# One-head attention levels of an eight-core convolution kernel: sums under the maximum, logarithms in the shift, wide scores

## The chip, the cores and the metric

The kernel runs on the eight cores of one Trainium2 chip, one image per core, with no exchange between cores. The metric is the device time of the slowest core in microseconds. A core has TensorE (PE in the profile; its weight loads are PEld), VectorE (DVE), ScalarE (ACT), GpSimd (POOL) and SyncE (SP), each of which works through its own list of instructions in order; semaphores tie them together. PSUM, where TensorE writes, is used here as four pairs of banks, A to D.

## The reference, cut to what matters

Four layers are applied in turn to x of 8 x 128 x 24 x 24. The first is a small bilinear layer and the second a four-head attention with group norm. The third and fourth have the one-head attentions that the change touches:

```python
# third layer: x is 128 x 576 per image, q and k have 16 channels
energy = einsum('bmi,bmj->bij', q, k)
wmat = softmax(energy, axis=-1)
x = alpha[0] * einsum('bcj,bij->bci', v, wmat) + x
# fourth layer
xs = bn_relu(conv2d(x, w_sam, 1), ...)            # 3x3
m = softmax(einsum('bcs,bct->bst', scale * q, scale * k))   # scale = 16 ** -0.25
xs = gamma_sam * einsum('bst,bct->bcs', m, v) + xs
xc = bn_relu(conv2d(x, w_cam, 1), ...)            # 3x3, then channel attention "cam"
return conv2d(concatenate([xs, xc], axis=1), w_out, 1)
```

## The kernel before, in words

The program calls the one-head attention of the third layer level 2 and that of the fourth level 3. The image's 576 points are cut into five chunks (`CHUNKS`: four of 128 and one of 64). High accuracy in the scores comes from splitting q and k in a rounded (`hi`) and a remainder (`lo`) part, stacked in `q_stack1` and `k_stack1` (`stack`, L917). The three-by-three convolutions are split in the same way: one (`conv 0`, for w_sam, `direct`) as 54 products in two parts of the image (`PARTS`), the others (`conv 1` for w_cam, `conv 2` for w_out) by Winograd's scheme with 36 and 72 products. Winograd's inputs are formed by VectorE and GpSimd (`wino_inputs`), rounded by ScalarE (`round_inputs`), and their remainders are taken by VectorE (the "low" entries of `WINO_STEPS`). The taps are combined by GpSimd (`wino_middle`, `wino_lows`) and partly rounded by ScalarE (`round_taps`).

`_late_order` (L152) holds the order of all steps behind the four-head attention. Each engine runs over the same list and issues what belongs to it, so the list is each engine's program order; GpSimd's part is written out by hand at L580 and following. `_plan` gives every PSUM use its pair of banks, in the order of use; `take` waits until the pair is free, `wait_full` and `wait_drained` wait for its products or its readers.

For a chunk c of queries a level does this. `max1` (TensorE) computes its scores against all 576 keys; VectorE's `top1` takes the negated maximum of a row. `row1` turns the 128 maxima into a row by a product with the identity, ScalarE copies the row behind the query stack, and `scores1` computes the scores transposed, keys on partitions, in five products of 128 columns, with the maximum subtracted by one extra row. ScalarE's `exps1` takes the exponentials into `probs1`. `weighted1` multiplies five blocks of them, as weights, by the values with a column of ones, 129 columns; `normalise1` (VectorE) takes the reciprocal of the sum in the last column and scales; `transposed` (`yT`) turns the result back to channels on partitions, and `attended` adds the residual. The chunks follow each other, with the steps of neighbouring chunks interleaved. In level 3, pieces of `conv 1` stand between them. `FILL` adds products of no use that keep TensorE going while it waits.

Between the levels stand `conv 0`, the Relu of its two parts on ScalarE (`relu`), the query/key products `qk 3 0` and `qk 3 1`, one for each part, and the first of `conv 1`. Behind level 3 come the channel attention (`ycT`, `gram`, `PcT`, `cam_out`) and `conv 2`.

GpSimd's hand-written part before:

```python
wino_middle(0)
wino_lows(0)
wino_middle(1)
wino_inputs(0)
pool.wait_ge(wino_in_lo[0][WINO[-1]], 1)
wino_lows(1)
```

Of the kernel before, what the change touches and what calls it, by code (L numbers as in the profile page):

```python
# [66 lines left out]
SH1, SZ1, SL1 = 4 * MID, 96, 97  # L67
# [4 lines left out]
RESIDUAL = [(0, 16, 2), (16, H, NC - 1)]  # L72

PARTS = [(0, 13), (13, H)]
# [9 lines left out]
FILL = {"load": 9, "max": 1, "stats": 6, "hn": 8, "row1": {(3, 0): 2},  # L84
        "st1": {(2, 0): 2, (2, 1): 2, (3, 0): 2}}
# [65 lines left out]

def _late_order():  # L152

    mx, row, st, pv, yT = ({n: [(kind, n, c) for c in range(NC)] for n in (2, 3)}
                           for kind in ("max1", "row1", "st1", "pv1", "yT"))
    conv = lambda which, n: ("conv", which, n)
    m, r, s, p, y = mx[2], row[2], st[2], pv[2], yT[2]
    order = [m[0], m[1], ("vT1", 2, 0), ("vT1", 2, 1), r[0], s[0], m[2], r[1], s[1], m[3], r[2], p[0], s[2], m[4], r[3],  # L160
             p[1], s[3], r[4], p[2], s[4], y[0], y[1], y[2], p[3], p[4], conv(0, 6), y[3], y[4],
             conv(0, PRODUCTS - 6 + 15), ("qk", 3, 0), conv(0, PRODUCTS - 15), conv(1, 8), ("qk", 3, 1), ("vT1", 3, 0),
             ("vT1", 3, 1), conv(1, 8)]
    m, r, s, p, y = mx[3], row[3], st[3], pv[3], yT[3]
    order += [m[0], conv(1, 2), m[1], r[0], s[0], m[2], conv(1, 4), r[1], conv(1, 4), s[1], m[3], p[0],
              r[2], conv(1, 4), s[2], m[4], p[1], r[3], conv(1, 6), s[3], p[2], r[4], y[0], y[1], s[4], p[3], ("ycT",),
              p[4], y[2], y[3], y[4], ("gram",),
              conv(2, 12), ("PcT",), conv(2, 6), ("cam_out",), conv(2, 2 * WINO_ALL - 18)]
    return order


def _plan():
# [14 lines left out]
    counts = {"qk": (1, 1), "vT1": (1, 2), "max1": (1, 1), "row1": (2, 3), "pv1": (NC, NC), "yT": (NC, len(RESIDUAL)),  # L187
              "ycT": (1, 2), "gram": (1, 1), "PcT": (1, 1), "cam_out": (2, 2)}
    pairs = {("qk", 3, 0): "A", ("qk", 3, 1): "B", ("vT1", 2): "C", ("vT1", 3): "D", ("max1", 3, 1): "D", "max1": "A",
             "row1": "B", "pv1": "D", "yT": "A", "ycT": "B", "gram": "B", "PcT": "B", "cam_out": "B"}  # L190
    turns = iter("DABACABCAB")
    for s in _late_order():
        use = s if s[0] in ("qk", "max1", "row1") else s[:2]
        if use in begun or s[0] == "st1":
            continue
# [22 lines left out]
def program(nc, x, weights, conv_w, out):  # L218
    with ExitStack() as ctx:
# [177 lines left out]
        def pv_tile(n, c):  # L397

            return uses["pv1", n].ap[0:CHUNKS[c][1], c % 2, 0:C + 1]
# [673 lines left out]
        def _(pe):  # L1073
# [305 lines left out]
            def weighted1(n, c):  # L1379
# [7 lines left out]
                if c >= 2:  # L1387
                    wait_drained(pe, ("pv1", n), c - 1)
# [92 lines left out]
```

## Time and profile before

| | |
|---|---|
| Median of 3 runs | 112.11 us (112.05 to 113.47) |
| Profiled execution | 113.15 us |
| Its span, slowest core (6) | 111.3 us, 2071 instructions |
| Spans of the eight cores | 109.7 to 111.3 us |
| TensorE / weight loads | 103.7 us (93%) / 79.5 us (71%) |
| VectorE / ScalarE / GpSimd | 70.7 (63%) / 55.7 (50%) / 57.3 us (51%) |

The span runs from the first to the last instruction; the execution's time also has what lies around it. A line of L1077 is the helper `one`, through which most single products of TensorE go, so these are told apart by their tiles. In the tiles' names the buffer numbers are left out: `q_stack`, `k_stack`, `nrm` and `vT` can be the buffers of the one-head levels, and `probs` is one large area whose later users are `probs1`, the images `xs`, `xc`, `y` and Winograd's whole inputs.

### The profile page before, as it was taken

Reading aid. Unit: us, or ns where it says so; the run is one execution under the profiler, and the core shown is the slowest. Engines: PE = TensorE matmul, PEld = TensorE weight load, DVE = VectorE, ACT = ScalarE, POOL = GpSimd, SP = SyncE. Lnnn points to the kernel's source line nnn. Section 1 sums busy time; section 2 is a strip of 40 time slices with the busy share of each in tenths; the row PEclk is TensorE's granted clock in tenths of the full one; section 3 lists DMA queues with packets and bytes.
Section 4 is the critical chain, followed back from the end, with each engine's and each line's share of the span. In section 5 each row is a group of like instructions: output and inputs, shape, how many; then the busy total and the mean of one; then the engine's idle time right before and its main releaser. Section 6 shows DMA issues by size and latency. Waiting matters only on the chain.

```text
span 111.3 us, 2071 instructions; the slowest of 8 cores (109.7 to 111.3 us)
## 1 busy us (share of the span) xinstructions
PE 103.7 (93%) x735; PEld 79.5 (71%) x735; DVE 70.7 (63%) x167; ACT 55.7 (50%) x116; POOL 57.3 (51%) x61
## 2 busy tenths in 40 slices
PE   6995999799989999999999999999999999999990
PEld 2554654567766555557769889999779988689980
DVE  6572256699989753657856366916774531989951
ACT  4196531999898887005365460234543365050510
POOL 8980002099995066208999932400599991424200
PEclk9999589999999999999999999999999999999998
DMA  2789991035400000000000000000000000000002
GB/s 77 170 145 299 308 285 46 9 91 121 106 3 0 0 6 0 0 0 0 6 0 0 0 0 6 3 0 0 0 0 6 0 0 0 0 0 6 3 0 106
DMA packets 3226, 5.01 MB, mean 45 GB/s; under 512 B 1424, under 2 KB 2064, under 8 KB 3216
## 3 DMA queue, kind: packets, MB, share of 16 engines
q1 hardware_dynamic: 2928, 4.57, 15.1%
q10 hardware_dynamic: 288, 0.31, 1.4%
q8 instruction: 6, 0.10, 0.3%
q14 instruction: 4, 0.03, 0.1%
HBM read 3.70 MB, written 0.29 MB: 36 GB/s over the span
## 4 chain that ended last, share of the span: by engine, by line
PE 82%; ACT 6%; DMA 4%; DVE 2%; issue 2%; ACTq 0%; DVEq 0%
PE ps_D L1391 11%; PE ps_B L1077 10%; PE ps_C L1330 9%; PE ps_A L1077 8%; PE ps_C L1307 7%; PE ps_C L1077 7%; PE ps_D L1077 6%; PE ps_D L1330 4%; DMA wts<-weights 4%; PE ps_C L1233 3%; PE ps_B L1233 2%; PE ps_D L1136 2%; PE ps_C L1251 1%; PE ps_A L1398 1%; PE ps_B L1413 1%
## 5 line engine op out<-in xcount | busy, mean ns | idle before, releaser
L1391 PE MATMUL ps_D<-vT,probs 128*128 128x129 f32 (+1 forms) x100 | 13.2, 278 | 0.0
L1391 PEld LDWEIGHTS ps_D<-vT,probs 128*128 128x128 f32 (+1 forms) x100 | 11.8, 180 | 0.5 <-issue 0.2
L567 POOL TENSOR_TENSOR wino_l<-conv_f,wino_h 128x384 fp32r<-128x384 f32 x6 | 6.0, 1006 | 8.8 <-DVE k_stack L980 8.5
L738 ACT ACTIVATE q_stack<-probs 128x312 fp32r<-128x312 f32 x8 | 3.7, 461 | 12.4 <-DVE probs L433 12.3
L933 DVE TENSOR_REDUCE nrm<-ps_A 128x1 fp32r<-128x576 f32 (+1 forms) x7 | 5.3, 755 | 4.5 <-PE ps_A L1077 4.5
L529 POOL TENSOR_TENSOR q_stack<-pair_sums,qk_parts 32x576 fp32r<-32x576 f32 x4 | 5.6, 1404 | 4.9 <-ACT pair_sums L657 4.6
L1077 PE MATMUL ps_B<-q_stack,k_stack 97*128 97x128 f32 (+5 forms) x50 | 7.8, 277 | 0.0
L459 POOL TENSOR_TENSOR pair_sums<-probs 128x576 f32<-128x576 f32 x3 | 4.7, 1572 | 5.8 <-ACT probs L684 5.7
L1077 PEld LDWEIGHTS ps_B<-q_stack,k_stack 97*128 97x128 f32 (+3 forms) x50 | 6.0, 177 | 1.4 <-ACT q_stack L701 1.0
L707 ACT ACTIVATE probs<-ps_B 128x512 f32<-128x512 f32 (+1 forms) x8 | 4.3, 539 | 5.3 <-PE ps_B L1077 5.3
L939 DVE RECIPROCAL rec<-ps_D 128x1 f32<-128x1 f32 (+1 forms) x10 | 1.7, 166 | 7.8 <-PE ps_D L1391 7.8
L1077 PE MATMUL ps_A<-ones 128*128 128x512 bf16 x15 | 5.5, 536 | 1.1 <-DVE minus_half L812 1.1
L557 POOL TENSOR_TENSOR wino_h<-pair_sums,conv_f 128x384 fp32r<-128x384 f32 x6 | 6.1, 1011 | 0.2
L459 DVE TENSOR_TENSOR pair_sums<-probs 128x576 f32<-128x576 f32 x5 | 3.7, 771 | 3.7 <-ACT probs L684 3.7
L558 POOL TENSOR_TENSOR pair_sums<-pair_sums,conv_f 128x384 f32<-128x384 f32 x6 | 6.0, 1002 | 0.0
L567 POOL TENSOR_TENSOR wino_l<-pair_sums,wino_h 128x384 fp32r<-128x384 f32 x6 | 6.0, 1016 | 0.0
L980 DVE TENSOR_TENSOR k_stack<-probs,q_stack 128x312 fp32r<-128x312 f32 x10 | 5.1, 519 | 0.7 <-ACT q_stack L738 0.3
L513 POOL TENSOR_TENSOR rstd<-var_eps,minus_half 128x1 f32<-128x1 f32 x1 | 0.6, 568 | 8.7 <-DVE var_eps L859 8.7
L684 ACT ACTIVATE probs<-ps_D 128x576 f32<-128x576 f32 x7 | 4.6, 650 | 0.9 <-PE ps_D L1077 0.8
L1077 PEld LDWEIGHTS ps_A<-ones 128*128 128x128 bf16 x15 | 1.9, 133 | 4.1 <-issue 2.5
L1330 PE MATMUL ps_C<-q_stack,wino_l 128*128 128x288 f32 x24 | 4.7, 299 | 0.0
L1330 PE MATMUL ps_C<-q_stack,wino_h 128*128 128x288 f32 x24 | 4.7, 303 | 0.0
(296 smaller groups left out, 289.9 us busy)
## 6 DMA issues: line engine op xcount, KB each, us to landing
conv_f<-conv_w SPq DMA_DIRECT2D x4, 576.0 KB, 9.0
k_stack<-qk_parts SPq DMA_DIRECT2D x12, 72.0 KB, 2.1
wts<-weights SPq DMA_DIRECT2D x1, 461.0 KB, 5.2
probs<-x SPq DMA_DIRECT2D x1, 288.0 KB, 3.3
wts<-weights ACTq DMA_DIRECT2D x1, 208.5 KB, 4.5
out<-probs SPq DMA_DIRECT2D x1, 156.0 KB, 1.8
out<-probs SPq DMA_DIRECT2D x1, 132.0 KB, 1.8
wts<-weights SPq DMA_DIRECT2D x1, 128.0 KB, 2.4
```

Of the source, the lines that this page charges most:

```text
L459: engine.tensor_tensor(pair_sums[:, g, i, 2 * t:2 * t + 2, :], first, second, ALU.add)\
L529: g.tensor_tensor(q_stack[2 * HD:SH, h, :], q_full[own], q_hi[own].bitcast(F32), ALU.subtract)\
L557: g.tensor_tensor(wino_h[:, n, i], both, g1, op).then_inc(wino_mid_hi[n], 1)
L558: g.tensor_tensor(wino_f[n][:, i], both, g1, op).then_inc(wino_f_ready[n], 1)
L567: g.tensor_tensor(wino_l[:, n, i], whole, wino_h[:, n, i].bitcast(F32), ALU.subtract)\
L933: v.tensor_reduce(nrm1[0:rows, c:c + 1], t.ap[0:rows, :, 0:NH], AX.XY, ALU.max, negate=True)\
L980: v.tensor_tensor(wino_in_l[n][i], wino_in[n][:, i], wino_in_h[n][i].bitcast(F32), ALU.subtract)\
L1077: return mm(ap, lhsT, rhs, start=True, stop=True)
L1233: ins = mm(t.ap[h * HD:(h + 1) * HD, 0, 0:NH], vT[:, j, h * HD:(h + 1) * HD], probs[:, j, h, g * NH:(g + 1) * NH], start=products[0] == (" ...
L1307: ins = mm(part_of(t, part), (conv_l if kind == 1 else conv_h)[:, tap, :], pads["x3", "l" if kind == 2 else "h"][:, r0 + ky:r1 + ky, kx:kx ...
L1330: ins = mm(t.ap[:, use.index(i, 2) - 2, 0:NH], (wino_l if kind[0] == "l" else wino_h)[:, n, i, ky, :], (wino_in_l if kind[1] == "l" else w ...
L1391: ins = mm(pv_tile(n, c), probs1[:, j, at:at + wide], vT1[:, j, :], start=j == 0, stop=j == NC - 1)
```

## The change

The denominators are now known ahead of the weighted products. ScalarE exponentiates the scores of `max1` in place, under the maximum, with a running sum per row (`es1`), then takes the logarithm of the sums of a half (`ln1`). VectorE subtracts it from the negated maximum (`sh1`), as a rounded part and a remainder, so the shift has two rows (SL1 is 98) and the transposed exponentials come out normalised. The log and the unrounded shift lie in PSUM, in unused columns of the pair that held the half's last scores. Queries are taken in two halves of 256 and 320 points (`LATE_CHUNKS`): scores have that many columns, the exponentials take two key chunks at once, and the weighted product has the values as weights and yields channels on partitions, so `normalise1`, `transposed` and their buffers are gone. Query scaling in level 3 moves from the exponential into the stacks (`lo_rows3`). In level 2 VectorE, not ScalarE, scales the values (`vc1`); the row is copied by VectorE. The order is a written table, `LATE`, with its pairs of banks; half-sums of `conv 1` (`ws1`) and the Relus of the channel branch (`relu1`) are steps of their own. The two parts of `conv 0` are of twelve rows each, the lower first. GpSimd's part has `wino_lows(1)` ahead of `wino_inputs(0)` and `wino_middle(2)` ahead of the wait. ScalarE loads one table by name at the start.

```diff
-SH1, SZ1, SL1 = 4 * MID, 96, 97
+SH1, SZ1, SL1 = 4 * MID, 96, 98
...
-RESIDUAL = [(0, 16, 2), (16, H, NC - 1)]
-
-PARTS = [(0, 13), (13, H)]
+
+LATE_CHUNKS = [(0, 1), (2, 3, 4)]
+
+
+
+RESIDUAL = {(1, 1): (11, H), (0, 2): (0, 11), (0, 1): (0, 10), (1, 2): (10, H)}
+
+PARTS = [(12, H), (0, 12)]
...
-FILL = {"load": 9, "max": 1, "stats": 6, "hn": 8, "row1": {(3, 0): 2},
-        "st1": {(2, 0): 2, (2, 1): 2, (3, 0): 2}}
+FILL = {"load": 9, "max": 1, "stats": 6, "hn": 8, "st1": {(2, 0, 0): 3}}
...
+LATE = """
+max1 2 0 D, max1 2 4 C, max1 2 1 A, es1 2 0, es1 2 4, max1 2 2 B, max1 2 3 D, es1 2 1, ln1 2 0, es1 2 3,
+es1 2 2, vT1 2 0 C, vT1 2 1 C, sh1 2 0, vc1 2, ln1 2 1, row1 2 0 A, st1 2 0 0 D, sh1 2 1, st1 2 0 2 C,
+row1 2 1 B, st1 2 0 1 A, pv1 2 0 1 D, st1 2 1 0 B, st1 2 1 1 C, pv1 2 0 4 D, pv1 2 0 0 D, st1 2 1 2 A,
+pv1 2 1 1 D, pv1 2 1 2 D, pv1 2 1 0 D, pv1 2 1 3 D, pv1 2 1 4 D, pv1 2 0 3 D, pv1 2 0 2 D, conv 0 42, qk 3 0 A,
+conv 0 12, conv 1 8, qk 3 1 B, vT1 3 0 D, conv 1 10, max1 3 0 A, es1 3 0, max1 3 1 B, es1 3 1, vT1 3 1 D, ws1,
+max1 3 3 A, ln1 3 0, conv 1 4, sh1 3 0, max1 3 2 D, conv 1 5, es1 3 3, max1 3 4 B, es1 3 2, row1 3 0 A,
+es1 3 4, conv 1 9, st1 3 0 0 D, ln1 3 1, st1 3 0 1 A, sh1 3 1, pv1 3 0 1 D, pv1 3 0 0 D, row1 3 1 A,
+st1 3 0 2 B, pv1 3 0 2 D, pv1 3 0 3 D, st1 3 1 2 A, st1 3 1 1 B, pv1 3 0 4 D, pv1 3 1 4 D, relu1, st1 3 1 0 A,
+pv1 3 1 3 D, pv1 3 1 2 D, ycT B, pv1 3 1 1 D, pv1 3 1 0 D, gram B, conv 2 12, PcT B, conv 2 6, cam_out B,
+conv 2 54
+"""
...
-    order = [m[0], m[1], ("vT1", 2, 0), ("vT1", 2, 1), r[0], s[0], m[2], r[1], s[1], m[3], r[2], p[0], s[2], m[4], r[3],
...
             wino_middle(0)
             wino_lows(0)
             wino_middle(1)
+            wino_lows(1)
             wino_inputs(0)
+            wino_middle(2)
             pool.wait_ge(wino_in_lo[0][WINO[-1]], 1)
-            wino_lows(1)
-            wino_middle(2)
             wino_lows(2)
...
+            s.preload_act_table_set("natural_log_exp_and_others")
...
+            def sums1(n, c):
+                rows = CHUNKS[c][1]
+                t = wait_full(act, ("max1", n, c))
+                act.wait_ge(nrm1_ready[n], of_level("max1", n).index(("max1", n, c)) + 1)
+                s.activation(t.ap[0:rows, :, 0:NH], t.ap[0:rows, :, 0:NH], ACT.Exp, bias=nrm1[0:rows, c:c + 1],
+                             accum_out=sum1[0:rows, c:c + 1])                    .then_inc(sum1_ready[n] if c in (last_sum(n, 0), last_sum(n, 1)) else t.drained, 1)
+
+            def logs1(n, g):
+                for c in LATE_CHUNKS[g]:
+                    if c != last_sum(n, g):
+                        wait_drained(act, ("max1", n, c))
+                act.wait_ge(sum1_ready[n], of_level("ln1", n).index(("ln1", n, g)) + 1)
+                act.wait_ge(stack1_set, STACK1_SET)
+                of, log, _ = small_columns(n, g)
+                s.activation(log, sum1[:, of], ACT.Ln).then_inc(log1_ready[n], 1)
+
+            def exps1(n, g, i):
+                of = key_pair(i)
+                rows = CHUNKS[of[-1]][1]
+                t = wait_full(act, ("st1", n, g, i))
+                cols = query_half(g)
+                s.activation(probs1[0:rows, of[0]:of[-1] + 1, cols], t.ap[0:rows, 0:len(of), 0:cols.stop - cols.start],
+                             ACT.Exp).then_inc(t.drained, 1)
...
+                elif step[0] == "es1":
+                    sums1(*step[1:])
+                elif step[0] == "ln1":
+                    logs1(*step[1:])
                 elif step[0] == "st1":
                     exps1(*step[1:])
+                elif step[0] == "relu1":
+                    for part in range(len(PARTS)):
+                        relu(1, part)
...
+                elif ends_half(step) and halves_done(step) == 2:
+                    round_inputs(step[1] - 2, WINO[1:2])
...
-                elif step == ("yT", 2, NC - 1):
-                    round_inputs(0, WINO[1:2])
...
+            def shifts1(n, g):
+
+                dve.wait_ge(nrm1_ready[n], max(of_level("max1", n).index(("max1", n, c)) for c in LATE_CHUNKS[g]) + 1)
+                dve.wait_ge(log1_ready[n], of_level("ln1", n).index(("ln1", n, g)) + 1)
+                of, log, shift = small_columns(n, g)
+                v.tensor_tensor(shift1_rows[:, of, 0], nrm1[:, of], log, ALU.subtract).then_inc(shift1_ready[n], 1)
+                link(v.tensor_tensor(shift, nrm1[:, of], log, ALU.subtract))
+                dve.wait_ge(shift1_ready[n], of_level("sh1", n).index(("sh1", n, g)) + 1)
+                v.tensor_tensor(shift1_rows[:, of, 1], shift, shift1_rows[:, of, 0].bitcast(F32), ALU.subtract)                    .then_inc(uses["max1", n, last_sum(n, g)].drained, 1)
+
+            def row1(n, g):
+                t = wait_full(dve, ("row1", n, g))
+                cols = query_half(g)
+                v.tensor_copy(q_stack1[SZ1:SL1, cols], t.ap[0:2, 0, 0:cols.stop - cols.start]).then_inc(t.drained, 1)
+
+            def values1(n, scale):
+
+                t = wait_full(dve, ("vT1", n))
+                v.tensor_scalar(vT1[:, 0:NC - 1, :], t.flat[:, 0:(NC - 1) * C].rearrange("p (c o) -> p c o", o=C),
+                                scale[0:128], None, ALU.mult).then_inc(t.drained, 1)
+                v.tensor_scalar(vT1[0:TAIL, NC - 1, :], t.flat[0:TAIL, (NC - 1) * C:NC * C], scale[0:TAIL], None,
+                                ALU.mult).then_inc(t.drained, 1)
...
+                r0, r1 = RESIDUAL[g, order]
+                t = wait_full(dve, ("pv1", n), order)
+                assert n == 3 or (g, order) in ((1, 1), (0, 2))
+                src = y_cols(n, r0 * W, r1 * W).rearrange("p (r c) -> p r c", c=W)
+                if n == 2:
+
+                    for part, done in (("h", x3_hi), ("f", t.drained)):
+                        v.scalar_tensor_tensor(rows_of(pads["x3", part], r0, r1), src, abv[:], before[:, r0:r1, :],
+                                               ALU.add, ALU.add).then_inc(done, 1)
+                    wait_drained(dve, ("pv1", 2), order)
+                    dve.wait_ge(x3_hi, order)
+                    v.tensor_tensor(rows_of(pads["x3", "l"], r0, r1), rows_of(pads["x3", "f"], r0, r1),
+                                    rows_of(pads["x3", "h"], r0, r1).bitcast(F32), ALU.subtract).then_inc(x3_lo, 1)
...
+            def row1(n, g):
+                t = take(pe, ("row1", n, g))
+                wait_drained(pe, ("max1", n, last_sum(n, g)))
+                for c in LATE_CHUNKS[g]:
+                    at, rows = CHUNKS[c]
+                    at -= query_half(g).start
+                    ins = one(t.ap[0:2, 0, at:at + rows], shift1_rows[0:rows, c, :], ident_r[0:rows, 0:rows])
                 ins.then_inc(t.full, 1)
 
+            def scores1(n, g, i):
+                cols = query_half(g)
+                t = take(pe, ("st1", n, g, i))
+                warm(t.ap[:, 0], FILL["st1"].get((n, g, i), 0))
+                wait_drained(pe, ("row1", n, g))
+                wait_drained(pe, ("qk", n, 1))
+                for j in key_pair(i):
+                    k_at, rows = CHUNKS[j]
+                    ins = one(t.ap[0:rows, j % 2, 0:cols.stop - cols.start], k_stack1[0:SL1, k_at:k_at + rows],
+                              q_stack1[0:SL1, cols])
+                ins.then_inc(t.full, 1)
+
+            def weighted1(n, g, j):
+
+                t = uses["pv1", n]
+                if ("pv1", n, g, j) == of_level("pv1", n)[0]:
                     wait_drained(pe, ("vT1", n))
                     pe.wait_ge(pool_set, POOL_SET)
                     pe.wait_ge(tail_clear, 1)
                     take(pe, ("pv1", n))
+                wait_drained(pe, ("st1", n, g, j // 2))
+                cols, products = query_half(g), of_level("pv1", n, g)
+                ins = mm(y_cols(n, cols.start, cols.stop), vT1[:, j, :], probs1[:, j, cols],
+                         start=products[0] == ("pv1", n, g, j), stop=products[-1] == ("pv1", n, g, j))
+                if products[-1] == ("pv1", n, g, j):
+                    ins.then_inc(t.full, 1)
```

## Rows read from the trace of the kernel before

**Rows 1.** The page: busy shares, and the granted clock in tenths.

```profile
PE 103.7 (93%) x735; PEld 79.5 (71%) x735; DVE 70.7 (63%) x167; ACT 55.7 (50%) x116; POOL 57.3 (51%) x61
...
PEclk9999589999999999999999999999999999999998
```

**Rows 2.** Span and mean clock of two cores.

```profile
core 4: 110.0 us, clock 1.000
...
core 6: 111.3 us, clock 0.980
```

**Rows 3.** Chain of waits, 59 to 103 us: start, us, what.

```profile
59.52 0.46 PE ps_B L1077 x5
...
60.30 1.17 PE ps_D L1391 x10
...
63.78 0.55 PE ps_A L1398 x3
...
66.71 1.12 PE ps_C L1307 x6
...
68.14 5.37 PE ps_C L1307 x36
73.51 0.53 PE ps_A L1077 x2
74.03 1.56 PE ps_C L1307 x12
...
76.65 0.45 PE ps_B L1077 x2
...
94.80 0.17 DVE rec L939
...
94.99 0.35 DVE probs L940
...
95.66 1.50 PE ps_B L1413 x10
...
101.18 2.38 PE ps_D L1330 x18
```

**Rows 4.** Timeline: start, us, engine, line, operation, tiles, shapes.

```profile
53.44 0.76 DVE L933 TENSOR_REDUCE nrm<-ps_D 128x1 fp32r<-128x576 f32 x1 [0.45 <-PE ps_D L1077]
...
54.12 0.75 DVE L933 TENSOR_REDUCE nrm<-ps_A 128x1 fp32r<-128x576 f32 x1
...
57.13 2.00 POOL L567 TENSOR_TENSOR wino_l<-pair_sums,wino_h 128x384 fp32r<-128x384 f32 x2
...
64.20 1.75 ACT L625 ACTIVATE wino_h<-conv_f 128x384 fp32r<-128x384 f32 x4
...
69.00 1.78 POOL L433 TENSOR_TENSOR probs<-x_f 128x312 f32<-128x312 f32 x2 [3.97 <-DVE x_f L956]
...
70.12 1.01 DVE L433 TENSOR_TENSOR q_stack<-x_f 128x312 fp32r<-128x312 f32 x1
71.05 0.47 DVE L433 TENSOR_TENSOR probs<-x_f 128x312 f32<-128x312 f32 x1
...
79.91 0.76 DVE L933 TENSOR_REDUCE nrm<-ps_A 128x1 fp32r<-128x576 f32 x1 [0.70 <-PE ps_A L1077]
```

**Rows 5.** Groups by shape, ScalarE: busy us, mean ns.

```profile
L684 ACT ACTIVATE probs<-ps_D 128x576 f32<-128x576 f32 x7 | 4.6, 650 | 0.9 <-PE ps_D L1077 0.8
...
L598 ACT ACT_TABLE_LOAD x1 | 1.3, 1283 | 1.7 <-PEq L1475 1.7
...
L636 ACT ACTIVATE x<-ps_D,pb 128x576 f32<-128x576 f32 x1 | 0.7, 740 | 3.3 <-DVE hn L870 3.3
...
L731 ACT ACTIVATION_READ_ACCUMULATOR probs<-ps_B,cbias 128x1 f32 x1 | 0.2, 193 | 0.0
```

**Rows 6.** Windows of core 6: from:to, us, busy of PE, PEld, DVE, ACT, POOL; PEclk.

```profile
8.00:9.00 1.00, 0.24 (x1) 0.00 (x0) 0.14 (x1) 0.97 (x2) 0.06 (x1) 1.00 0.83 254
...
12.00:13.00 1.00, 1.00 (x4) 0.70 (x3) 0.00 (x0) 0.40 (x1) 0.00 (x0) 0.50 0.97 309
```

More of the change, by code:

```diff
@@ L395, in program, with query_half, key_pair, of_level @@
         pieces = {2: HALVES, 3: [(r0 * W, (r1 - r0) * W) for r0, r1 in PARTS]}
[L397 to L408 removed]
+        def query_half(g):
+            first, last = CHUNKS[LATE_CHUNKS[g][0]], CHUNKS[LATE_CHUNKS[g][-1]]
+            return slice(first[0], sum(last))
+        def key_pair(i):
+            return [j for j in (2 * i, 2 * i + 1) if j < NC]
+        def y_cols(n, at, to):
+            start = 512 - CHUNKS[LATE_CHUNKS[1][0]][0]
+            return uses["pv1", n].flat[:, start + at:start + to]
+        late_order = _late_order()[0]
+        def of_level(kind, *of):
+            return [s for s in late_order if s[0] == kind and s[1:1 + len(of)] == of]
+        def last_sum(n, g):
+            return [s[2] for s in of_level("es1", n) if s[2] in LATE_CHUNKS[g]][-1]
+        def small_columns(n, g):
+            chunks = LATE_CHUNKS[g]
+            bank = uses["max1", n, last_sum(n, g)].ap[:, 0]
+            return (slice(chunks[0], chunks[-1] + 1), bank[:, 480:480 + len(chunks)], bank[:, 496:496 + len(chunks)])
+        def ends_half(step):
+            return step[0] == "pv1" and of_level(*step[:3])[-1] == step
+        def halves_done(step):
+            last = [of_level("pv1", step[1], g)[-1] for g in range(2)]
+            return sorted(last, key=late_order.index).index(of_level(*step[:3])[-1]) + 1
         def points(image, part):
@@ L1337, in top1 @@
                 t = take(pe, ("max1", n, c))
-                if c == 0:
-                    pe.wait_ge(stack1_set, 4)
+                if ("max1", n, c) == of_level("max1", n)[0]:
+                    pe.wait_ge(stack1_set, STACK1_SET)
                     pe.wait_ge(stack_ready[n], 2)
                     wait_drained(pe, ("qk", n, 0))
-                if c == next(i for i, (k_at, k_rows) in enumerate(CHUNKS) if k_at + k_rows > pieces[n][0][1]):
+                second_at, second = pieces[n][1]
+                if at < second_at + second and second_at < at + rows:
                     wait_drained(pe, ("qk", n, 1))
@@ L1355, in values1 @@
                 src = x2[:] if n == 2 else xs[:].rearrange("p r c -> p (r c)")
-                last = pieces[n][0][1] // 128
-                for c, (at, rows) in [*enumerate(CHUNKS)][slice(0, last) if part == 0 else slice(last, NC)]:
+                first_at, first = pieces[n][0]
+                for c, (at, rows) in enumerate(CHUNKS):
+                    if (first_at <= at and at + rows <= first_at + first) != (part == 0):
+                        continue
                     ins = one(t.flat[0:rows, c * C:(c + 1) * C], src[:, at:at + rows], w(f"v{n}T"))
```

195 lines of the change are left out of this document (65 added, 130 removed).

## The prediction

> **What bounds the kernel now.** I read the page's busy shares first, then cores and clock, the chain of waits from 53 us on, the timeline around its turns, and the groups for durations. TensorE is busy 93% of the span [rows 1], so what ends last is its program order. Core 6, the slowest, is 1.3 us longer than core 4, and its clock is below 1 [rows 2]. In the chain [rows 3] level 2 (the first one-head attention; first reduction at 53.44 [rows 4]) runs up to the direct convolution, whose 36 products start at 68.14, but six had been slipped in from 66.71. The last twelve, of 264 columns, take 1.56, 0.13 each; the 36 are 21 of 312 columns and 15 of 264 in 5.37, so (5.37 - 1.95)/21 = 0.16 for the wide ones. The six are worth 0.95 us, so the convolution starts in effect at T2 = 67.2. Level 3 is from the first reduction at 79.91 [rows 4] to the channel product at G = 95.66 [rows 3].
>
> The profiled execution took 113.15 us for a span of 111.3, so 1.85 lie around it; it stands 1.04 above the median, 112.11. I work in span and subtract the difference from the median.
>
> **What TensorE loses, per level.** Scores: 25 matmuls of 128 columns, five in 0.46 us [rows 3], 2.3 us, become ten of 256 or 320. Fp32r with 288 columns goes at 2.38/18 = 0.132 [rows 3]; scaled, 0.125 and 0.15: 1.4 us, 0.9 saved. Weighted sums: 50 instructions, ten in 1.17 us [rows 3], 5.85 us, become ten of two instructions each, 0.53 for two at 312 columns and 0.45 at 264 [rows 3]: 0.44 and 0.54, 4.9 us, 0.95 saved. The five transposes back, 0.55 for three [rows 3], about 0.9, go. Together 2.75 per level, 5.5 in all, and the 0.6 us that the chain gives to the last reciprocal and scaling in level 3 [rows 3]. The two direct halves become equal: 0.16 and 0.13 become 0.145 twice, no gain.
>
> Here the page "TensorE: Matmul & The Clock Gate" of the Trainium skill (Back-to-back issue gap) speaks against the widening: it gives a 128-column matmul with its weight load some 81 ns and a 512-column one 131, by which the narrow scores would cost 2.0 us and the wide ones at least 0.8 to 1.3. The row shows 92 ns for the narrow ones [rows 3]; the sum goes by it.
>
> **What it adds.** ScalarE: five exponentials 128x576 with bias and accumulator, written over their input in PSUM. No row has that destination; bounded by the same shape into SBUF on either side, it is taken as that. With a bias that shape takes 0.74, without 0.65; the accumulator read adds 0.19, both overlapping by 0.1 [rows 5]: pitch 0.73, about 0.8 alone. Two logs of two or three columns at 0.2 (nearest: that read, of one column, 0.19). VectorE: three small operations per half, 0.5 us with their waits (a reciprocal and what waits for it start 0.19 apart [rows 3]); the wide row copy 0.3 to 0.35; in level 2 the V copies, 0.85. Off it: ten reciprocals and scalings. A log has no row: below I bound it by 0.2 and by two table loads around it, 2.6 [rows 5]; I take 0.2, as one load stands ahead of all. Memsets and the two small constants on VectorE lie before 53 us under reductions that nobody waits for: nothing, and 0.3 without that cover. No DMA is added or moved.
>
> **Level 2, walked.** Reductions start at 53.44, 0.69 apart [rows 4], and the fifth ends at 56.95 (its scores wait for the pair that the first exponential frees at 55.07, and TensorE stands meanwhile, with the V products of level 2 queued behind). Exponentials of chunks 3 and 2 end at 58.55, the log at 58.8, the second shift at 59.4 behind the first row copy, its row on TensorE at 59.65. From there TensorE has its work without a gap: scores 0.25 + 0.75, ten weighted products 2.2 + 2.7: 5.9, so T2 = 65.5. The last shift, row copy and exponential groups (0.55 to 0.7 each, back to back to 62.6) stay ahead of their products. Gain 1.7. Bounds: all of 2.75 saved, or 0.5 if the pauses cost double.
>
> **The stretch between the levels.** This is where I put the loss. Before, ScalarE rounds its taps at 64.20, 1.75 us, and GpSimd forms two inputs at 69.00 [rows 4]. Now ScalarE's order has the rounding of input 2 ahead of the taps, and GpSimd has `wino_lows(1)`, which waits for those taps, ahead of `wino_inputs(0)`. From T2: VectorE writes three images of either half and inputs 1 and 2 (0.45 to 0.5 each), T2 + 3.1; ScalarE rounds input 2 (0.47) and the taps of image 1 (0.87), T2 + 4.5; GpSimd's four lows at 0.98, T2 + 8.4, its two inputs 0.9 each, T2 + 10.25. Behind GpSimd's first input stands VectorE's `low 1`, and behind that the query/key stacks of level 3; behind its second stands ScalarE's rounding of input 0, then the second direct Relu (0.59) at T2 + 11.35, for which TensorE's `qk 3 1` waits. TensorE arrives after 42 + 12 direct products, one projection and six Winograd products: 6.1 + 0.5 + 1.7 + 0.8 = T2 + 9.1, and at both waits it stands.
>
> GpSimd then starts `wino_middle(2)` at once, five operations of 1.0, so VectorE's lows and input 3 run beside it. Such an operation with two SBUF operands took 0.47 with GpSimd idle and 1.01 beside it [rows 4]. I take 0.95 each for the five (`low 1`, `low 2`, input 3, `low 0`, `low 3`), since GpSimd has no pause there, and keep 0.48 as the lower bound. With four stack operations of 0.5, which read PSUM, from T2 + 9.3: 4.75 + 2.0 = T2 + 16.05, less overlaps, first reduction at T2 + 15.95 = 81.45. Before it was 12.7 after T2. Loss 3.25, bounds 0 (all hidden) and 4.3.
>
> **Level 3, walked from its first reduction, 0.** The durations are those above: reductions 0.76, exponentials 0.8 alone and 0.73 in a row, V copies 0.95 (512 columns with a scale, 0.69 by the 0.74 for 576, and a short one). Two exponentials to 2.3; V copies to 3.2 and log to 3.45 on ScalarE, the log behind them in its order; shift 4.0; chunk 3 to 4.2; chunk 2 to 5.6 (its reduction is behind the shift); chunk 4 to 6.3; the 36 Winograd products are spent at 5.9; first scores' exponentials, the second log, 7.55; shift and row copy 8.6; four more groups with the Relus (0.57 each) between them, 12.25; the last two products, G at 13.45. Before 15.75: gain 2.3, bounds 0.8 and 3.5. ScalarE, 10 us of work in 12, is its bound instead of TensorE.
>
> **Behind G.** One VectorE operation of 0.5 more stands before input 1 than under the last transpose, input 2 and `cmax` come later: 0.3 lost, hidden in part by the 1.5 us product. The tail is unchanged.
>
> **Sum.** -1.7 + 3.25 - 2.3 + 0.3 = -0.45: 112.7 for a profiled execution, 111.7 for the median.
>
> **Rivals.** (A) VectorE isn't held up: its five operations stay at 0.48, the first reduction is at T2 + 14.25, 1.7 earlier, 110.0. For it: in part of the time GpSimd is between operations. Against: each of the operations beside GpSimd was long.
> (B) GpSimd's late inputs don't delay either, as if it worked ahead: 3.3 back, 108.4. Only if taps are rounded earlier than the order says.
> (C) The clock falls once between the levels. TensorE stands 74.5 to 75.9, 76.2 to 76.9 and 79.3 to 80.7. In the trace it was busy 0.24 of the us from 8, and in that from 12 it ran at 0.50 of its clock, the lower level of 1.2 GHz, though busy all of it [rows 6]; a core with such a fall is 1.3 us longer than one without [rows 2]: 113.0. Against it: core 4, with the same program, ran at 1.000 through the same early pause.
> (D) Slower: the clock falls again and again, between the levels, in level 3, whose idle is 2.4 us in five pieces, and behind G, at 1.3 each: 111.7 + 3.9 = 115.6. Two falls give 114.3, so it decides from the third on. Against: before, the clock's tenths stay at 9 from the seventh slice to the last but one [rows 1].
> (E) The change doesn't do what it says: logarithm and exponential don't share the table, and each of the four logs costs a load before and one behind it, eight at 1.28 [rows 5]: 122. Against: the change loads one table by name ahead of all.
> The page "ScalarE: Activation LUTs" of the Trainium skill (Table sets: the hidden batching unit) names the set with both functions; no row of before shows it.
>
> **How the numbers follow.** Forecast 0.42, A 0.26, B 0.07, C 0.17, D 0.06, E 0.02. About 2% is what a measurement tells from no change: 109.9 and 114.35. Half of A and all of B are below, 0.20, with a little of the forecast's lower bound 0.22. D and E are above: 0.08. Within: 0.70. Range 109.6 to 113.4: A's time less level 3's bound in part, C's plus half of a us.
>
> **What would show it.** Direct convolution starting near 65.5; GpSimd's lows of image 1 near 70 and its inputs near 74; `qk 3 1` starting near 77; first reduction of level 3 near 81.5; 13.5 us from it to the channel product; clock 1.00 behind 16 us. It is wrong if GpSimd's inputs still come at 69 or TensorE has no pauses there.

## The result, and the profile after

After took 115.02 us (median of 4 runs, 114.66 to 116.49), before 112.08 beside it: a ratio of 1.022 with an interval of 1.012 to 1.032. Every ratio here leaves out executions in which one half of the chip was held back or that took over 1.5% longer than the kernel's fastest; the medians keep them. The forecast was 111.7 and the range ended at 113.4: the kernel became slower, and by more than any case I gave, save the two unlikeliest. The profiled execution took 114.98 us for a span of 113.2.

The page of after, its busy line and its granted clock:

```profile
PE 100.4 (89%) x630; PEld 74.3 (66%) x630; DVE 72.5 (64%) x169; ACT 60.0 (53%) x120; POOL 57.7 (51%) x60
...
PEclk9999999999999999999999999999955899999998
```

TensorE has 3.3 us less work and 105 instructions fewer than in [rows 1], so the change did what it says, and yet the span is longer: TensorE now stands idle for 11% of it, where it was 7%, and its clock has a dent in slices 30 to 32 of the 40, from 82 to 91 us, where before it had none. The span by core:

```profile
core 0: 110.5 us, clock 0.985
...
core 5: 113.2 us, clock 0.967
```

The chain of waits of core 5 (start, us, what), from the first reduction of level 2 to the first of level 3:

```profile
52.13 0.77 DVE nrm L994
...
61.40 2.71 PE ps_D L1475 x10
...
67.74 0.46 ACT q_stack L793
68.20 0.83 ACT wino_h L670 x2
...
69.20 3.93 POOL wino_l L611 x4
73.13 1.38 POOL probs L477 x2
...
74.77 1.28 DVE k_stack L1055
...
78.16 0.62 DVE k_stack L1055
...
80.56 0.52 PE ps_A L1156 x2
...
81.11 0.77 DVE nrm L994
```

This is the stretch where before the chain ran over TensorE's direct convolution, `conv 0` [rows 3]. It now leaves TensorE: ScalarE rounds input 2 and then the taps, GpSimd forms the four remainders of image 1 and only then its two inputs, VectorE takes the remainder behind each input at 1.28 us, and the first scores of level 3 (80.56) wait for its stacks. The table gives four stages, from starts in the timeline; the second row counts the six products of `conv 0` that before slipped in early as the prediction's T2 does. Where the clock doesn't fall, a stage agrees between nearly all cores to 0.05 us, so the stages tell effects apart that the whole time can't.

| us | level 2: first reduction to direct convolution | to level 3's first reduction | level 3, to the channel product | to TensorE's end | sum |
|---|---|---|---|---|---|
| before | 14.63 | 11.85 | 15.67 | 12.76 | 54.91 |
| before, six early products counted to the second stage | 13.68 | 12.80 | 15.67 | 12.76 | 54.91 |
| predicted for after | 12.06 | 15.95 | 13.45 | 13.06 | 54.52 |
| after, core 0, where the fall touches it least | 12.55 | 16.32 | 14.27 | 13.12 | 56.26 |
| after, core 5 | 12.65 | 16.33 | 15.89 | 13.13 | 58.00 |

Without the clock after is 1.35 us behind before, where I had it 0.4 ahead; on core 5 the clock adds 1.7 us to level 3. Together that is about the measured 2.9. TensorE's windows on core 5 (from:to, us, PE busy, PEclk, DMA share, GB/s):

```profile
77.00:78.00 1.00, 1.00 (x8) 1.00 0.00 0
78.00:79.00 1.00, 0.45 (x4) 1.00 0.00 0
79.00:80.00 1.00, 0.00 (x0) 1.00 0.00 0
80.00:81.00 1.00, 0.44 (x3) 1.00 0.00 0
81.00:82.00 1.00, 1.00 (x9) 0.87 0.00 0
82.00:83.00 1.00, 0.29 (x2) 0.50 0.00 0
...
88.00:89.00 1.00, 1.00 (x7) 0.71 0.00 0
```

TensorE stands 2.1 us for the stacks, and behind that pause its clock goes to 0.50, the lower level of 1.2 GHz, and stays there into the 89th us. All eight cores show such a fall between 79 and 89 us. Cores 2, 4 and 5 have the longest, about twice the others'; level 3 is 15.9 us on cores 4 and 5 and 15.3 on core 2.

### The profile page after: what moved, and what is told of

It reads as the page before. It is cut to its first block, busy times and chain, and to the rows that moved or that the text cites. A ratio compares the mean times of both kernels' runs of the same rounds, so it can differ in the third digit from the quotient of the medians.

```text
span 113.2 us, 1885 instructions; the slowest of 8 cores (110.5 to 113.2 us)
## 1 busy us (share of the span) xinstructions
PE 100.4 (89%) x630; PEld 74.3 (66%) x630; DVE 72.5 (64%) x169; ACT 60.0 (53%) x120; POOL 57.7 (51%) x60
## 4 chain that ended last, share of the span: by engine, by line
PE 68%; DVE 13%; ACT 7%; issue 5%; POOL 5%; DVEq 0%; ACTq 0%; POOLq 0%
PE ps_A L1156 13%; PE ps_D L1475 8%; PE ps_C L1409 8%; PE ps_C L1156 7%; PE ps_D L1156 6%; PE ps_B L1156 6%; PE ps_D L1409 4%; POOL wino_l L611 3%; PE ps_C L1312 3%; PE ps_B L1312 2%; DVE k_stack L1055 2%; PE ps_C L1330 1%; DVE nrm L994 1%; ACT probs L765 1%; PE ps_B L1330 1%
## 5 line engine op out<-in xcount | busy, mean ns | idle before, releaser
L1475 PE MATMUL ps_D<-probs,vT 128*128 128x256 f32 (+1 forms) x40 | 11.2, 410 | 0.7 <-ACT probs L765 0.6
L1055 DVE TENSOR_TENSOR k_stack<-probs,q_stack 128x312 fp32r<-128x312 f32 x10 | 7.3, 746 | 6.4 <-POOL probs L477 6.2
L1475 PEld LDWEIGHTS ps_D<-probs,vT 128*128 128x128 f32 x40 | 7.0, 189 | 2.7 <-ACT probs L765 1.3
L477 POOL TENSOR_TENSOR probs<-sam_f 128x312 f32<-128x312 f32 x2 | 2.0, 996 | 13.0 <-DVE sam_f L1040 13.0
L1156 PE MATMUL ps_A<-q_stack,k_stack 98*128 98x288 f32 (+4 forms) x20 | 5.4, 343 | 0.2 <-ACT probs L729 0.2
L1409 PE MATMUL ps_C<-k_stack,wino_h 128*128 128x288 f32 x21 | 4.6, 332 | 1.0 <-DVE k_stack L1055 1.0
L1409 PEld LDWEIGHTS ps_C<-q_stack,wino_h 128*128 128x128 f32 x24 | 4.2, 222 | 0.5 <-ACT q_stack L793 0.4
L1409 PEld LDWEIGHTS ps_C<-k_stack,wino_h 128*128 128x128 f32 x21 | 3.7, 218 | 1.4 <-DVE k_stack L1055 1.2
L953 DVE TENSOR_REDUCE nrm<-ps_C 128x1 fp32r<-128x576 f32 (+1 forms) x6 | 4.5, 749 | 0.1
L1156 PE MATMUL ps_D<-q_stack,k_stack 98*128 98x288 f32 (+1 forms) x18 | 4.2, 313 | 0.3 <-DVE q_stack L1010 0.3
```

What stands on the lines that cost most here:

```text
L953: v.tensor_reduce(nrm[0:rows, h, c:c + 1], t.ap[0:rows, :, 0:NH], AX.XY, ALU.max, negate=True)\
L1055: v.tensor_tensor(wino_in_l[n][i], wino_in[n][:, i], wino_in_h[n][i].bitcast(F32), ALU.subtract)\
L1156: return mm(ap, lhsT, rhs, start=True, stop=True)
L1409: ins = mm(t.ap[:, use.index(i, 2) - 2, 0:NH], (wino_l if kind[0] == "l" else wino_h)[:, n, i, ky, :], (wino_in_l if kind[1] == "l" else w ...
L1475: ins = mm(y_cols(n, cols.start, cols.stop), vT1[:, j, :], probs1[:, j, cols], start=products[0] == ("pv1", n, g, j), stop=products[-1] == ...
```

## The experiments

The runs were made on three chips, one to four on the first, five to eight on the second and nine to twelve on the third, each with the kernel before beside it. Before was 113.4, 113.5 and 113.1 there, so ratios and stages are compared, not bare times. "Second stage" and "level 3" are the second and third of the four stages above.

**One: the taps early.** Theory: ScalarE's taps behind input 2 are what makes GpSimd late.

```diff
                 elif ends_half(step) and halves_done(step) == 2:
+                    if step[1] == 2:
+                        for n in (1, 2):
+                            round_taps(n)
                     round_inputs(step[1] - 2, WINO[1:2])
```

and the same loop taken out at the first `conv` step.

> The changed kernel with one move in ScalarE's order: the taps of images 1 and 2 are rounded ahead of the rounding of input 2, behind the last exponentials of level 2, where ScalarE stood 5.9 us. Theory Q (the chain ScalarE taps, GpSimd lows of image 1, GpSimd inputs, VectorE and ScalarE behind them makes TensorE stand, and the clock falls over the pauses): GpSimd's lows of image 1 start near 64 instead of 69.2, its inputs near 67.7 instead of 73.1, the first reduction of level 3 is 12.2 us behind the direct convolution's start instead of 16.3, no core's clock falls behind 16 us, and the time is 108.5 to 110. Rival W (level 3's own chain of exponential sums, log, shift and row makes the pauses and the fall): the pauses between the levels go, but the clock still falls in level 3 and the time stays above 112.

Ratio to before 0.981 (0.969 to 0.993), median 111.34 where I expected 108.5 to 110. Second stage 12.96 on six cores and 12.32 on two, level 3 14.23 on every core, no fall in it. GpSimd and VectorE on core 2 (start, us, engine, line, operation, tiles, shapes):

```profile
63.23 1.00 POOL L611 TENSOR_TENSOR wino_l<-conv_f,wino_h 128x384 fp32r<-128x384 f32 x1
...
67.37 1.86 POOL L477 TENSOR_TENSOR probs<-x_f 128x312 f32<-128x312 f32 x2
```

```profile
69.50 2.51 DVE L1055 TENSOR_TENSOR k_stack<-probs,q_stack 128x312 fp32r<-128x312 f32 x2
...
77.07 0.76 DVE L994 TENSOR_REDUCE nrm<-ps_A 128x1 f32<-128x576 f32 x1 [0.32 <-PE ps_A L1156]
```

GpSimd's remainders run while it would stand idle, its inputs are formed at 67.37, and VectorE's remainders are still long, 2.51 for two, but early enough to be hidden. The expected 12.2 was short by 0.8; TensorE waited 0.4 of it for the first direct Relu. The two cores with 12.32 had a fall of the clock in level 2 instead, at 54 to 63 us, and 14.6 us for that level: I had not expected it. The next run asks whether GpSimd's order matters with the taps left late.

**Two: GpSimd's order of before.**

```diff
             wino_middle(1)
-            wino_lows(1)
             wino_inputs(0)
-            wino_middle(2)
             pool.wait_ge(wino_in_lo[0][WINO[-1]], 1)
+            wino_lows(1)
+            wino_middle(2)
             wino_lows(2)
```

> The changed kernel with GpSimd's order of the kernel before: inputs of image 0, the wait, then the lows of image 1, the middles and lows of image 2; ScalarE's order as changed. Theory Q: GpSimd's inputs come within 1.5 us behind the images (near 67), the first reduction of level 3 is 12 us behind the direct convolution, none of VectorE's five operations there runs beside GpSimd, time 108.5 to 110, the same as with early taps or 0.5 less. Rival W: above 112, with a fall of the clock in level 3.

Ratio 0.989 (0.972 to 1.006), second stage 13.17, level 3 14.23 on every core. The median, 112.77, was above the 108.5 to 110 expected, and an interval this wide doesn't tell the kernel from before; the reading rests on the stages. So either of the two moves alone, undone, gives 3.2 to 3.4 of the 16.33 us back. Neither by itself is the whole loss.

**Three: only `wino_middle(2)` behind the wait.**

```diff
             wino_lows(1)
             wino_inputs(0)
-            wino_middle(2)
             pool.wait_ge(wino_in_lo[0][WINO[-1]], 1)
+            wino_middle(2)
             wino_lows(2)
```

> The changed kernel with only the middles of image 2 moved behind GpSimd's wait for VectorE's last remainder; the lows of image 1 still stand ahead of the inputs. It takes away the work that runs beside VectorE and leaves the late inputs. Theory Q with a shared port: inputs still near 73, VectorE's remainders 0.48 us each instead of 0.9 to 1.3, first reduction 14.6 instead of 16.3 us behind the direct convolution, time 1.7 less by that and perhaps a shorter pause for the clock: 111.5 to 113.3. Rival (the late inputs alone set it): first reduction still above 16, time 115.

Ratio 0.989 (0.978 to 1.000), second stage 14.00, level 3 14.23, no fall there. It parts the two mechanisms that my prediction had added up. It also says which pause the clock followed: TensorE's pauses of 0.96 and 0.20 us near 74 and 75 us are still there on core 1, the one of 2.1 is gone, and no core falls. GpSimd and VectorE on core 1:

```profile
72.81 1.41 POOL L477 TENSOR_TENSOR probs<-x_f 128x312 f32<-128x312 f32 x2
78.21 1.00 POOL L598 TENSOR_TENSOR pair_sums<-conv_f 128x384 f32<-128x384 f32 x1 [3.99 <-DVE k_stack L1055]
```

```profile
73.64 1.31 DVE L1055 TENSOR_TENSOR k_stack<-probs,q_stack 128x312 fp32r<-128x312 f32 x2 [6.23 <-POOL probs L477]
...
75.84 0.48 DVE L477 TENSOR_TENSOR probs<-x_f 128x312 f32<-128x312 f32 x1
76.24 0.48 DVE L1055 TENSOR_TENSOR k_stack<-probs,q_stack 128x312 fp32r<-128x312 f32 x1
```

GpSimd's inputs are as late as in after, but once GpSimd is idle the operations behind them take 0.48 each (the first of the two remainders, 1.31 together, still runs beside GpSimd's second input). The same operations in after, core 5:

```profile
73.92 2.12 DVE L1055 TENSOR_TENSOR k_stack<-probs,q_stack 128x312 fp32r<-128x312 f32 x2 [6.22 <-POOL probs L477]
...
76.93 1.30 DVE L477 TENSOR_TENSOR probs<-x_f 128x312 f32<-128x312 f32 x1
78.16 1.28 DVE L1055 TENSOR_TENSOR k_stack<-probs,q_stack 128x312 fp32r<-128x312 f32 x1
```

From 16.33 to 14.00, 2.3 us are the price of `wino_middle(2)` running beside VectorE; from 14.00 to the 13.17 of experiment two, 0.8 us are the remainders ahead of the inputs.

**Four: products of no use ahead of level 3's scores.** Eight of them at the first `max1` of level 3, behind its wait for the stacks.

```diff
+                if ("max1", n, c) == ("max1", 3, 0):
+                    warm(t.ap[:, 0], 8)
                 if at < second_at + second and second_at < at + rows:
```

> The changed kernel with eight products of no use (512 columns, about 0.22 us each) on TensorE in the pause ahead of the first scores of level 3, where it stood 2.1 us; nothing else moves. It measures the clock's part. Theory Q: no core's clock falls near 82, level 3 takes 13.5 us from its first reduction instead of 16, time 112 to 112.8. Rival (the fall comes from the pauses inside level 3, at 79 to 83, or costs nothing as ScalarE bounds level 3): time within 0.6 of 115.0.

Ratio 1.021 (1.006 to 1.035), as after, where I expected 112 to 112.8 us and the median was 115.94. The clock no longer fell in level 3, which was 14.23 on all cores, but the fills stood behind the wait, not in it, and the second stage was 17.6: 1.3 us more. The run says that the fall goes when TensorE works more there; its time doesn't give the fall's price, since one loss took the other's place.

**Five: GpSimd's new order in the kernel before**, the edit of experiment two the other way round, in before.

> The kernel before with GpSimd's order of after and nothing else. There ScalarE rounds the taps at 64.20, ahead of its rounding of input 2, so `wino_lows(1)` can run in the four microseconds in which GpSimd stood idle up to 69.00. My theory (GpSimd's new order costs only together with ScalarE's late taps): the two inputs of GpSimd stay near 69, the first reduction of level 3 comes 12.8 to 13.5 behind the effective start of the direct convolution (12.8 in before; some of VectorE's remainders now fall beside GpSimd's `wino_middle(2)` and may take 1.0 for 0.5), and the time is that of before to +0.7 us. Rival (the order of GpSimd costs by itself): inputs of GpSimd near 73, first reduction at 15 or more, +2 us or more.

Ratio 1.009 (1.005 to 1.012); the medians lie 0.8 us apart, where I expected up to 0.7. The second stage is 12.31 instead of 11.85; all others are as before. VectorE and GpSimd on core 2:

```profile
67.69 1.87 POOL L433 TENSOR_TENSOR probs<-x_f 128x312 f32<-128x312 f32 x2
69.52 1.26 POOL L554 TENSOR_TENSOR pair_sums<-conv_f 128x384 f32<-128x384 f32 x1
```

```profile
71.04 2.50 DVE L980 TENSOR_TENSOR k_stack<-probs,q_stack 128x312 fp32r<-128x312 f32 x2
```

The inputs aren't late (the inputs of before follow the same image, [rows 4]); the two remainders took 2.50 for 1.09 in before. So the order costs half a us by itself; with late taps it costs 3.2 (16.33 against 13.17).

**Six: both undone**, experiments one and two in one kernel.

> After with the taps rounded early and with GpSimd's order of before. In the run with early taps alone TensorE stood 0.41 us for the first direct Relu, and had no other pause up to the first scores of level 3, so the stretch had become TensorE's own 12.5 us. Theory (TensorE's order is the bound once the taps are early): first reduction 12.6 to 13.0 behind the start of the convolution, 110 to 111.3 us, no measurable difference from early taps alone. Rival (GpSimd's and VectorE's side still holds it): below 12.2 and 0.5 us or more faster than early taps alone.

Ratio 0.985 (0.975 to 0.994); second stage 12.31 on all eight cores, below the 12.96 of early taps alone. I expected 12.6 to 13.0, so GpSimd's side still held 0.65 us; the rival had less than 12.2. The truth lay between them, and in the whole time the two can't be told apart. With this stage the account closes, taken in this order: 12.3 with both undone, +0.85 for late taps, +0.8 for the remainders ahead of the inputs, +2.3 for `wino_middle(2)` beside VectorE, 16.3.

**Seven: the fill in the pause itself**, nine products ahead of the wait.

```diff
+                if ("max1", n, c) == ("max1", 3, 0):
+                    warm(t.ap[:, 0], 9)
                 if ("max1", n, c) == of_level("max1", n)[0]:
                     pe.wait_ge(stack1_set, STACK1_SET)
                     pe.wait_ge(stack_ready[n], 2)
```

> After with nine products of no use placed ahead of the wait for the stacks, in TensorE's pause of 2.1 us between the direct convolution's last companions and the first scores of level 3 (the earlier attempt had them behind that wait, where they made the pause longer). Theory (the fall of the clock behind the pauses costs up to 1.6 us on the slowest cores, nothing else changes): conv start to first reduction 16.3 as in after or 0.2 more, level 3 14.2 to 14.3 on all eight cores instead of 14.2 to 15.9, no fall behind 78 us, 113.3 to 114.0 us. Rival (the clock's fall is hidden behind ScalarE's work): level 3 as in after on the slowest core, 115 us.

Ratio 1.014 (1.006 to 1.023), 115.0 us. Level 3 was 14.23 on every core and the second stage 16.33, so the edit did what it was for; but the slowest core of the profiled execution was one whose clock had fallen at 12 to 15 and at 56 to 59 us. The rival's stage is refuted, and the expected 113.3 to 114.0 was missed. With no run of after on that chip the whole time says nothing of the fall's price, and I repeated the run with after beside it (below).

**Eight: the second row product earlier in level 3**, in the kernel with early taps.

```diff
-sh1 3 1, pv1 3 0 1 D, pv1 3 0 0 D, row1 3 1 A,
+sh1 3 1, row1 3 1 A, pv1 3 0 1 D, pv1 3 0 0 D,
```

> After with early taps, and in level 3 the second row product (`row1 3 1`) ahead of the four weighted products in the list instead of behind them. In after the second shift ended 7.7 us after the level's first reduction, but the row product stood behind four weighted products on TensorE and the row copy ended at 9.2, where my walk of the level had 8.6. Theory (this place in TensorE's order is the part of level 3 that I missed): row copy 0.4 to 0.6 earlier, level 3 13.7 to 14.0 instead of 14.23, and the whole 0.2 to 0.5 us faster than early taps alone. Rival (ScalarE and TensorE have as much work behind it whichever comes first): level 3 14.1 to 14.4, no difference.

My theory fell. Level 3 was 14.70 on all cores instead of 14.23, though the row copy did come earlier. VectorE and TensorE on core 5, whose first reduction of level 3 was at 77.80:

```profile
86.17 0.48 DVE L1010 CAST q_stack<-ps_A 2x320 fp32r<-2x320 f32 x1 [0.58 <-PE ps_A L1156]
```

```profile
85.73 0.40 PE L1156 MATMUL ps_A<-ident_r,shift_rows 128*2 128x128 f32 x3 [1.15 <-DVE shift_rows L1005]
86.06 1.13 PE L1475 MATMUL ps_D<-probs,vT 128*128 128x256 f32 x4
...
91.41 1.24 PE L1475 MATMUL ps_D<-probs,vT 128*128 128x320 f32 x4
92.50 1.13 PE L1492 MATMUL ps_B<-probs 128*128 128x128 f32 x8
```

The copy ends 8.85 us into the level, 0.5 earlier than in the other kernels. But TensorE stood 1.15 us ahead of the row instead of 0.65 ahead of the weighted products, and from the row to the channel product it works without a pause. The pause moved forward by half a us, and the end with it. So the second half of level 3 is bound by TensorE, not by ScalarE. In the whole time (ratio 0.985, 0.976 to 0.994) it can't be seen.

**Nine to twelve: on one chip.** After unchanged; experiment seven again; experiment six again; and experiment six with four products of no use in TensorE's early pause near 9 us:

```diff
             tn = take(pe, ("n",))
+            warm(tn.ap[:, 0], 4)
             wait_drained(pe, ("v",))
```

> After, unchanged, beside the kernel before and three others on one chip, because its first runs were on another chip than the experiments. Theory: 1.5% to 2.5% slower than before, with a fall of the clock at 79 to 88 us on every core. Rival (the first result was one chip's): within 1% of before.

> After with nine products of no use in TensorE's pause ahead of level 3, again, now beside after on the same chip. In the stages it had no fall behind 78 us and 14.23 us for level 3 on every core, where after had up to 15.89. Theory (the fall is a part of the loss of its own): 0.5 to 1.5 us faster than after beside it, 1% to 1.5% slower than before. Rival (the slowest core is one that fell early, in whose time the later fall was not decisive): within 0.4 us of after.

> After with the taps rounded early, GpSimd's order of before, and four products of no use ahead of the first product with the exponentials of the first layer (near 9 us), where TensorE stood up to 1.5 us on the cores whose clock then was at its half from 10 to 14 us. Theory (the slowest core is set by that early fall, 1.3 to 1.7 us, and it follows the pause): no core with a fall at 10 to 14 us, 0.5 to 1.5 us faster than the same kernel without the four. Rival (the four products delay the cores that had no pause as much as they help the others, or the fall comes all the same): within 0.4 us of it.

> After with the taps rounded early and GpSimd's order of before, again, as the companion of the kernel with four early products, and as the candidate that beats both. Theory: 1.5% to 2.5% faster than before and 4% faster than after beside it; stages 12.56, 12.3, 14.23, 13.12 us on cores without a fall. Rival (its advantage over before was within the spread of the runs): within 1% of before.

| | median us | ratio to before, interval | second stage | level 3 |
|---|---|---|---|---|
| before | 113.11 | 1 | 11.85 | 15.67 |
| after | 115.71 | 1.026 (1.020 to 1.033) | 16.3 to 16.7 | 14.2 to 16.0 |
| after, fill in the pause | 114.67 | 1.010 (1.005 to 1.016) | 16.33 | 14.23 |
| early taps, GpSimd's order of before | 109.83 | 0.973 (0.967 to 0.980) | 12.32 | 14.23 |
| the same, four early products | 109.97 | 0.978 (0.971 to 0.985) | 12.32 | 14.23 |

The first result was no accident of a chip. The stages of the profiled executions give the price of the clock: level 3 was 15.8 to 16.0 us on six cores of after and 14.23 on all with the fill, 1.6 to 1.7 us, and no other stage changed by as much. What of it reaches the slowest core's time is less sure. By the ratios the fill takes off 1.6%, 1.8 us; by the medians of all executions, 1.0 us. In some executions of the filled kernel the slowest core had a mean clock of 0.97, so falls elsewhere take back part of the gain. TensorE of the filled kernel, core 5, in the same windows as above:

```profile
78.00:79.00 1.00, 1.00 (x7) 1.00 0.00 0
79.00:80.00 1.00, 1.00 (x7) 1.00 0.00 0
80.00:81.00 1.00, 0.85 (x6) 1.00 0.00 0
81.00:82.00 1.00, 0.91 (x8) 1.00 0.00 0
82.00:83.00 1.00, 0.24 (x2) 1.00 0.00 0
```

The four early products gained nothing: their kernel showed no fall near 10 us in its profiled execution, but neither did its companion, so that run doesn't tell what such a fall costs the whole. The kernel with both moves undone is the fastest but for its companion, from which the intervals don't tell it: 2.7% faster than before, and by the two ratios 5.2% faster than after. It keeps all of the attention's rewriting and drops only the two changes of place around GpSimd.

## Why the prediction was wrong, by its own steps

Three terms of the sum and one rival failed. The term of level 3 took ScalarE for the bound and left TensorE's remaining work unadded, 0.78 us; level 2's scores were priced too low and one row product not at all, 0.5 in all; VectorE beside GpSimd was priced too low between the levels, 0.37; and the fall of the clock, rival C, was left out of the sum on the word of one core, and cost up to 1.66.

**Level 2, forecast T2 = 65.5, that is 12.06 us behind the first reduction: 12.55 measured.** The mechanism was right, the size was off by 0.5. On core 5 the walk holds to the second row product, 6.07 us in, where I had 6.21. From there I counted 5.85 us and TensorE took 6.6. The scores were dearer than priced, and the row product ahead of them had no price. TensorE's timeline there:

```profile
58.20 0.40 PE L1156 MATMUL ps_B<-ident_r,shift_rows 128*2 128x128 f32 x3
58.53 0.50 PE L1156 MATMUL ps_A<-q_stack,k_stack 98*128 98x256 f32 x2
59.13 0.67 PE L1475 MATMUL ps_D<-probs,vT 128*128 128x256 f32 x2
59.45 0.65 PE L1156 MATMUL ps_B<-q_stack,k_stack 98*128 98x320 f32 x2
59.93 0.45 PE L1156 MATMUL ps_C<-q_stack,k_stack 98*128 98x320 f32 x2
60.22 1.03 PE L1475 MATMUL ps_D<-probs,vT 128*128 128x256 f32 x4
60.90 0.50 PE L1156 MATMUL ps_A<-q_stack,k_stack 98*64 98x320 f32 x1
61.24 3.72 PE L1475 MATMUL ps_D<-probs,vT 128*128 128x320 f32 x14
```

Taken from start to start, the seven score products cost 0.60 + 0.48 + 0.29 + 0.34 = 1.7 us. I had put 0.25 + 0.75 = 1.0 there, and nothing for the row product ahead of them, 0.33 (58.20 to 58.53); the ten pairs of weighted products took 4.5 for 4.9. A score group that follows weighted products costs more than one that follows its like (0.48 against 0.29 for two of 320 columns). With the first three, 0.56 us, the ten cost about 2.3 us, what the 25 narrow ones cost before. The 0.9 that I had saved there was not saved at all. The measured 2.3 also stands against my estimate from the Trainium skill ("TensorE: Matmul & The Clock Gate", Back-to-back issue gap), by which the wide ones cost at least 0.8 to 1.3: as a lower bound it agrees, and it lay far below.

**Between the levels, forecast 15.95 behind T2: 16.33 measured.** The path was right in this step, and the size nearly: GpSimd's remainders until T2 + 8.35 (8.4 forecast), its inputs until 9.7 (10.25), `qk 3 1` at 75.62, 10.8 behind T2 (76.85, 11.35, forecast). What was mis-sized is the price of VectorE beside GpSimd: I took 0.95 for each of five operations, 4.75. The first two took 2.12 together, the next two 1.30 and 1.28, and the fifth, with GpSimd waiting, 0.46: 5.2. Rival A, that VectorE isn't held up, is refuted by experiment three: that hold-up alone is 2.3 us, more than the 1.7 I had priced it at. Rival B is refuted by the chain.

**Level 3, forecast 13.45: 14.23 measured, the largest miss of the sum.** I followed ScalarE and closed with "ScalarE, 10 us of work in 12, is its bound instead of TensorE". ScalarE's part was right up to the second log (done 7.3 us in on core 0, 7.55 forecast). What failed is the bound behind it. TensorE on core 3 of experiment seven, where the first reduction is at 80.14:

```profile
87.58 1.10 PE L1477 MATMUL ps_D<-probs,vT 128*128 128x256 f32 x4 [0.65 <-ACT probs L765]
88.33 0.59 PE L1156 MATMUL ps_A<-ident_r,shift_rows 128*2 128x128 f32 x3
...
93.28 1.24 PE L1477 MATMUL ps_D<-probs,vT 128*128 128x320 f32 x4
94.37 0.79 PE L1494 MATMUL ps_B<-probs 128*128 128x128 f32 x5
```

From the first weighted product, 7.44 us in, to the channel product at 14.23 there is no pause: 6.8 us of TensorE's work. By my own prices that is 6.5, which gives 13.95: weighted products 4.9; six scores at 0.125 and 0.15, 0.875; the row, three narrow products, 0.25; and 0.5 for the five products of the channel branch, at the 0.092 of a narrow product. Adding up TensorE's remaining work at 7.4 would have found two thirds of the miss; the rest fits the dearer scores. Experiment eight shows that it is TensorE's work that counts there.

**Behind the channel product:** +0.3 forecast, +0.36 measured.

The four misses (0.5, 0.37, 0.78, 0.06) make 1.7, and turn the forecast -0.45 into +1.3.

**The clock, rival C, chance 0.17.** I forecast the three pauses near where they came (74.5 to 75.9, 76.2 to 76.9 and 79.3 to 80.7; on core 5 the last was 78.45 to 80.56) and then argued from one core that had passed an early pause with its clock whole [rows 2]. That was the wrong witness: in before six of eight cores passed the early pause, but after's pauses between the levels were 1.0, 0.2 and 2.1 us within six, and every core fell. The first two were shorter than I had them, the last longer, 2.1 for 1.4, since the VectorE operations ahead of it took longer; and by experiment three it is the last that counts. The cost in level 3 was 1.6 to 1.7 us on the slowest cores, for the 1.3 that I took from one core's span. It differed by core: 0.04 us on core 0 and 1.66 on core 5. Where a program has no wait between cores, the slowest one sets the time, so a fall that strikes all has to be priced at its worst case. Rival D did not occur: in the profiled execution each core fell once there. Rival E, table loads, is refuted: after has one load in all.

So the time is C's mechanism on top of a sum that had the wrong sign, not one of my cases with its number.

## What to carry to other kernels

Walk the queue of each engine that could bind, not only the one that seems to: where the engine you follow hands over, add up what the others still have to do from that instant. An order written by hand must be checked in pairs, as the two changes of place made here, ScalarE's taps and GpSimd's order, cost 0.85 and 0.65 us alone and 4.0 together in the stage between the levels. And when a forecast itself puts new pauses of TensorE where there were none, a core that once kept its clock through another pause is no evidence: price the fall, and at the slowest core.

## What the runs showed of the hardware that I had not expected

- A VectorE operation with two SBUF operands of 128x312 took 0.48 us with GpSimd idle (experiment three), and 1.28 to 1.30 beside `wino_middle(2)` (after): 2.7 times, more than the 1.01 of [rows 4]. GpSimd's own operations of 128x384 took 1.14 to 1.25 beside them, and 1.00 alone. Operations that read PSUM beside the same GpSimd work, the stacks of 64x288, took 0.44 to 0.46 in both.
- An exponential of 128x576 written over its own input in PSUM, with bias and accumulator, takes 0.71 and the read 0.19, pitch 0.73: the estimate of that destination by its neighbours in [rows 5] held.
- In seven of the ten experiments with the rewritten level 2 the profiled execution has one or two cores whose clock fell at 54 to 63 us, behind a pause of 1.0 us in which level 2's fifth scores wait for a free pair of banks; the others, and both profiles of after, had none with the same pause. What decides between cores there stays open.
- Nine fills (products of no use) of 512 bf16 columns took 2.1 us of a 2.1 us pause and delayed the products behind it by less than 0.05 us: put ahead of the wait, they cost nothing; put behind it, the eight cost 1.3 us.
